# Attention scores with four heads on four row groups of TensorE: operands in two float32r parts, moved inside SBUF

### What does this kernel compute?

```python
q, k, v = split(x @ Wq.T + bq), split(x @ Wk.T + bk), split(x @ Wv.T + bv)
q_stp, k3, v3 = q @ Wqs.T + bqs, k @ Wks.T + bks, v @ Wvs.T + bvs
scores = (einsum('bhqd,bhkd->bhqk', q, k)
          + einsum('bhqc,bhkc->bhqk', q_stp, cross(k3, v3))) * temp
o = einsum('bhqk,bhkd->bhqd', softmax(scores), v)
x = layernorm(x + o @ Wo.T + bo)
x = layernorm(x + relu(x @ W1 + b1) @ W2 + b2)
```

### Which lines change?

Each float32 operand is split in two float32r parts (a 4-byte TensorE type) instead of three of bfloat16. A head gets 32 rows: three products of 8 rows, and 8 rows for the key bias and the maximum (two parts each). Head `hh` of a group stands on rows `32*hh` to `32*hh+31`. A maximum tile is two heads by half of the keys instead of one head by all keys, so that the four matmuls of a step use four different row groups. The loads read the parts from SBUF and write the stacked rows in SBUF; the stores to DRAM are gone. Cut to its core:

```diff
-        q_op = sb("q_op", [P, H // 2, TOK], BF16)
+        q_op = sb("q_op", [P, GROUPS, TOK], F32)
...
-LOAD_DMAS, LOAD_KB_DMAS, SHIFT_DMAS, STORE_DMAS = 4, 2, 2, 6
+LOAD_DMAS, LOAD_KB_DMAS, SHIFT_DMAS = 7, 4, 8
...
-    return [(n // (2 * TILES), n % (2 * TILES) // GH, n % GH ^ 1) for n in range(first, last)]
+    return [(n // (2 * TILES), n % (2 * TILES) // GH, n % GH // 2, 1 - n % 2) for n in range(first, last)]
...
-                    nc.tensor.matmul(bank[:], k_op[rows, 2 * g + pair, c * P:(c + 1) * P],
-                                     q_op[rows, 2 * g + pair, qh * HALF:(qh + 1) * HALF],
+                    rows = rows_of(hh)
+                    nc.tensor.matmul(bank[:], k_op[rows, g, c * P:(c + 1) * P].bitcast(F32R),
+                                     q_op[rows, g, qh * HALF:(qh + 1) * HALF].bitcast(F32R),
...
-                        for kh in range(2):
-                            mm = nc.tensor.matmul(half_of(bank, kh), q_op[r:r + KB, 2 * g + pair, q0:q0 + P],
-                                                  half_of(k_op[r:r + KB, 2 * g + pair], kh), start=True, stop=True)
+                        for n in range(2):
+                            rows = rows_of(first_head + 2 * n)
+                            mm = nc.tensor.matmul(half_of(bank, n), q_op[rows, g, q0:q0 + P].bitcast(F32R),
+                                                  half_of(k_op[rows, g], kh).bitcast(F32R), start=True, stop=True)
...
-                        nc.vector.tensor_reduce(neg_max[:, unit % 2, hh, t:t + 1], bank[:], AX_X, ALU.max,
+                        nc.vector.tensor_reduce(part_max[:, unit % 2, kh, t, first_head::2],
+                                                bank[:].rearrange("p (n k) -> p n k", k=HALF), AX_X, ALU.max,
...
-                        then(nc.gpsimd.tensor_copy(part[0:rows, 0, :], v[:]))
-                        then(nc.gpsimd.tensor_tensor(r, v[:], part[0:rows, 0, :], ALU.subtract))
-                        then(nc.gpsimd.tensor_copy(part[0:rows, 1, :], r))
-                        nc.gpsimd.tensor_tensor(part[0:rows, 2, :], r, part[0:rows, 1, :],
-                                                ALU.subtract).then_inc(S["parts_split"], 1)
+                        then(nc.gpsimd.tensor_copy(upper, v))
+                        nc.gpsimd.tensor_tensor(lower, v, upper, ALU.subtract).then_inc(S["parts_split"], 1)
...
+                        for op, to in enumerate((q_op, k_op)):
+                            for n, which in enumerate(SLOTS[op]):
+                                source = (high if which == HIGH else val)[op]
+                                sp.dma_start(slot_rows(to, n, g), source[heads]).then_inc(group_loaded[g], 16)
+                        sp.dma_start(slot_rows(q_op, REST, g), q_rest[:]).then_inc(group_loaded[g], 16)
...
-                        sp.dma_start(stacked_max[i % 2], max_row[:]).then_inc(S["max_stored"], 16)
-                        sp.wait_ge(S["max_stored"], seg.after("max_stored", (kind, i)))
+                        for part in (HIGH, LOW):
+                            for t in range(HT):
+                                at = GH * (HT * part + t)
+                                sp.dma_start(rest_rows(q_op, MAX_AT_D[part], g, qh * HALF + t * P, P),
+                                             max_row[at:at + GH, :]).then_inc(shift_loaded[i % 2], 16)
```

More of the change, by code:

```diff
@@ L30 @@
 BF16 = mybir.dt.bfloat16
+F32R = mybir.dt.float32r
 ACT = mybir.ActivationFunctionType
@@ L45 @@
 FC = INTER // P
-KM = 6 * HD
-KB = KM + 3
-KS = KB + 3
+HEAD_ROWS = 32
+REST = 3
+KB_AT_D, MAX_AT_D = (0, 1), (2, 3)
+HIGH, LOW = 0, 1
+SLOTS = ((HIGH, HIGH, LOW), (HIGH, LOW, HIGH))
 FIRST_WARMING, WHILE_SPLIT, WARMING, KEEPING_WARM, WHILE_NORM = 8, 5, 10, 4, 22
@@ L81 @@
     "v": {"row": 1},
-    "split": {"split": 1, "pool_step": 3},
-    "split_first": {"split": 1, "dve_step": 3},
-    "store_kb": {"kb_stored": 32},
+    "split": {"split": 1, "pool_step": 1},
+    "split_first": {"split": 1, "dve_step": 1},
     "stage_v": {"staged": 1},
-    "max_split": {"max_split": 1, "dve_step": 3},
-    "max_rows": {"score": 1, "max_stored": 16},
+    "max_split": {"max_split": 1, "dve_step": 2},
+    "max_rows": {"score": 1},
     "resid": {"resid": 16, "resid_bo": 1},
@@ L98 @@
 }
-NAMES = ("score", "row", "pv", "saved", "x", "split", "stored0", "stored1", "stored2", "stored3", "kb_stored", "loaded0", "loaded1", "loaded2", "loaded3",
-         "staged", "max_split", "max_stored", "shift0", "shift1", "resid", "resid_bo", "ln_stats", "ln1", "x1_b2", "out",
+NAMES = ("score", "row", "pv", "saved", "x", "split", "loaded0", "loaded1", "loaded2", "loaded3",
+         "staged", "max_split", "shift0", "shift1", "resid", "resid_bo", "ln_stats", "ln1", "x1_b2", "out",
          "out_stored", "dve_step", "pool_step")
-LOAD_DMAS, LOAD_KB_DMAS, SHIFT_DMAS, STORE_DMAS = 4, 2, 2, 6
+LOAD_DMAS, LOAD_KB_DMAS, SHIFT_DMAS = 7, 4, 8
 KB_AT = 32
@@ L390, in by_tile, with rows_of, slot_rows, rest_rows @@
             return bank.rearrange("p (t d) -> p t d", d=D)
-        def head_rows(hh):
-            return 64 * (hh % 2), hh // 2
+        def rows_of(hh):
+            return slice(HEAD_ROWS * hh, HEAD_ROWS * (hh + 1))
+        def slot_rows(op, n, g):
+            return bass.AP(op, op[n, g, 0:1].offset, [[4 * GROUPS * TOK, GH * HD], [1, TOK]])
+        def rest_rows(op, d, g, at, width):
+            return bass.AP(op, op[4 * d + REST, g, at:at + 1].offset, [[HEAD_ROWS * GROUPS * TOK, GH], [1, width]])
+        def high_of(which):
+            return high[which][:] if which < 2 else kb_parts[:, HIGH]
+        def low_of(which):
+            return val[which][:] if which < 2 else kb_parts[:, LOW]
         block = ctx.enter_context(nc.Block())
@@ L424, in max_pass @@
                     for tile in tiles:
-                        unit, t, hh = tile
-                        r, pair = head_rows(hh)
+                        unit, t, kh, first_head = tile
                         qh, g = divmod(unit % UNITS, GROUPS)
-                        if t == 0 and hh == 1:
+                        if t == 0 and kh == 0 and first_head == 1:
                             wait(pe, group_loaded[g], seg.after(f"loaded{g}", ("load_kb", g)) if unit >= UNITS
@@ L599, in job @@
                         if i == 0:
-                            wait(act, S["parts_split"], seg.base["split"])
+                            for g in range(GROUPS):
+                                wait(act, group_loaded[g], seg.after(f"loaded{g}", ("load_kb", g - GROUPS)))
                         if kind == "q":
@@ L615, in job @@
                         bank = filled((kind, i))
-                        wait(act, S["max_stored"], seg.after("max_stored", (kind, i)) - 16)
-                        nc.scalar.activation(max_row[:], bank[:].bitcast(BF16)[0:GH * 3 * HT, 0:P],
+                        before = (i - 1) % 2
+                        wait(act, shift_loaded[before], seg.after(f"shift{before}", (kind, i - 1)))
+                        nc.scalar.activation(max_row[:].bitcast(F32R), bank[0:2 * GH * HT, 0:P],
                                              ACT.Identity).then_inc(S["score_read"], 1)
@@ L704, in job @@
                         which, half = i
-                        rows = KB_ROWS if which == 2 else P
                         cols = slice(HALF * half, HALF * (half + 1))
-                        v, part, r = val[which][:, cols], parts[which][:, :, cols], rest[0:rows, cols]
+                        v = val[which][:, cols]
+                        upper, lower = high_of(which)[:, cols].bitcast(F32R), low_of(which)[:, cols].bitcast(F32R)
                         source = (("q", half), ("k", 2 * half + 1), ("kbias", 0))[which]
                         dve.wait_ge(S["score_read"], seg.after("score", source))
[L710 to L714, removed]
-                                                ALU.subtract).then_inc(S["parts_split"], 1)
+                        then(nc.vector.tensor_copy(upper, v))
+                        nc.vector.tensor_tensor(lower, v, upper, ALU.subtract).then_inc(S["parts_split"], 1)
                     elif kind == "v":
@@ L723, in job @@
                         buf = i % 2
[L725 removed]
+                        tile = ("max", (i, HT - 1, 1, 0))
                         dve.wait_ge(S["row_read"], seg.after("row", tile))
[L727 to L732, removed]
+                        upper, lower = max_parts[:, HIGH].bitcast(F32R), max_parts[:, LOW].bitcast(F32R)
+                        then(nc.vector.tensor_tensor(neg_max[:], part_max[:, buf, 0], part_max[:, buf, 1], ALU.min))
+                        then(nc.vector.tensor_copy(upper, neg_max[:]))
+                        nc.vector.tensor_tensor(lower, neg_max[:], upper, ALU.subtract).then_inc(S["max_split"], 1)
                     elif kind == "norm":
@@ L816, in job @@
                     if kind == "split":
-                        rows = KB_ROWS if i == 2 else P
```

(95 more changed lines are left out.)

67 lines of the change are left out of this document (28 added, 39 removed).

### Where does the old version spend its time?

The page is one execution under the profiler, slowest core; times in us unless marked ns, Lnnn a source line. Parts: engine busy times, 40 slices in busy tenths (PEclk is TensorE's granted clock), DMA queues, the critical chain, the costliest instruction groups (busy, mean ns, idle before and its releaser), DMA issues.

```text
span 872.5 us, 15489 instructions
## 1 busy us (share of the span) xinstructions
PE 791.9 (91%) x4955; PEld 237.3 (27%) x4957; DVE 714.3 (82%) x924; ACT 616.9 (71%) x1181; POOL 146.0 (17%) x163
## 2 busy tenths in 40 slices
PE   7489999899999999999988999989998999889976
PEld 4012222222322223322322223332232223222323
DVE  7689998898898888898978988889888988988212
ACT  3027878778777877778766887768876787778861
POOL 3000200420020401511020500702020200201021
PEclk9579999999999999999999999999999999999998
DMA  3750000082230000064212000026222000000000
GB/s 114 177 120 2 2 2 14 1 185 43 39 88 3 2 2 2 27 126 102 39 55 39 2 2 3 26 58 134 39 51 52 1 2 3 26 2 2 2 25 12
DMA packets 26130, 35.45 MB, mean 41 GB/s; under 512 B 5376, under 2 KB 14336, under 8 KB 26048
## 3 DMA queue, kind: packets, MB, share of 16 engines
q1 hardware_dynamic: 26048, 34.42, 17.6%
HBM read 18.94 MB, written 15.47 MB: 39 GB/s over the span
## 4 chain that ended last, share of the span: by engine, by line
PE 65%; DVE 18%; ACT 6%; issue 5%; DMA 4%; SPq 1%; POOL 0%; POOLq 0%; ACTq 0%; DVEq 0%
PE pv_bank L449 24%; PE score_bank L418 22%; DVE neg_max L767 12%; PE row_bank L435 7%; ACT probs L638 6%; PE row_bank L545 4%; PE score_bank L538 3%; DMA stacked_max<-max_row 2%; DMA q_op<-stacked_max 1%; PE score_bank L468 1%; PE row_bank L496 1%; DVE max_parts L730 1%; PE score_bank L480 1%; DVE max_parts L728 1%; DVE stats L675 1%
## 5 line engine op out<-in xcount | busy, mean ns | idle before, releaser
L767 DVE TENSOR_REDUCE neg_max<-row_bank 128x1 f32<-128x1024 f32 x512 | 613.2, 1221 | 98.6 <-PE row_bank L435 93.5
L638 ACT ACTIVATE probs<-score_bank 128x512 f32<-128x512 f32 x1024 | 550.7, 599 | 169.6 <-PE score_bank L418 167.1
L435 PE MATMUL row_bank<-k_op,q_op 51*128 51x512 bf16 x1024 | 328.6, 392 | 40.1 <-DVE neg_max L767 27.1
L418 PE MATMUL score_bank<-q_op,k_op 54*128 54x512 bf16 x1024 | 327.9, 383 | 26.2 <-ACT probs L638 14.6
L449 PE MATMUL pv_bank<-probs,v_cur 128*32 128x512 f32 x2048 | 273.6, 606 | 0.7 <-ACT probs L638 0.7
L418 PEld LDWEIGHTS score_bank<-q_op,k_op 54*128 54x128 bf16 x1024 | 74.3, 93 | 343.0 <-ACT probs L638 307.0
L435 PEld LDWEIGHTS row_bank<-k_op,q_op 51*128 51x128 bf16 x1024 | 70.3, 94 | 103.4 <-DVE neg_max L767 87.5
L804 POOL TENSOR_SCALAR rstd<-mean_var 128x4 f32<-128x4 f32 x16 | 3.7, 232 | 432.6 <-DVE mean_var L683 328.9
L449 PEld LDWEIGHTS pv_bank<-probs,v_cur 128*32 128x32 f32 x2048 | 40.3, 108 | 81.8 <-issue 59.7
L545 PE MATMUL row_bank<-wt,hid 128*128 128x128 f32 x256 | 36.2, 286 | 1.2 <-ACT hid L628 0.8
L538 PE MATMUL score_bank<-x1T,wt 128*128 128x512 f32 x64 | 35.2, 639 | 0.0
(11 more groups left out here) (96 smaller groups left out, 391.3 us busy)
## 6 DMA issues: line engine op xcount, KB each, us to landing
q_op<-stacked_q SPq DMA_DIRECT2D x32, 192.0 KB
k_op<-stacked_k SPq DMA_DIRECT2D x32, 192.0 KB
stacked_q<-q_parts SPq DMA_DIRECT2D x16, 192.0 KB, 2.8
stacked_k<-k_parts SPq DMA_DIRECT2D x16, 192.0 KB, 3.0
xT<-x_t SPq DMA_DIRECT2D x4, 512.0 KB, 4.5
stacked_q<-q_parts SPq DMA_DIRECT2D x16, 128.0 KB, 3.0
stacked_k<-k_parts SPq DMA_DIRECT2D x16, 128.0 KB, 3.1
resid_in<-x SPq DMA_DIRECT2D x8, 256.0 KB, 2.7
```

Source lines behind the costliest of these rows:

```text
L418: nc.tensor.matmul(bank[:], k_op[rows, 2 * g + pair, c * P:(c + 1) * P], q_op[rows, 2 * g + pair, qh * HALF:(qh + 1) * HALF], start=True, ...
L435: mm = nc.tensor.matmul(half_of(bank, kh), q_op[r:r + KB, 2 * g + pair, q0:q0 + P], half_of(k_op[r:r + KB, 2 * g + pair], kh), start=True, ...
L638: nc.scalar.activation(probs[:, c % PROBS_RING, hh, :], bank[:], ACT.Exp).then_inc(S["score_read"], 1)
L767: nc.vector.tensor_reduce(neg_max[:, unit % 2, hh, t:t + 1], bank[:], AX_X, ALU.max, negate=True).then_inc(S["row_read"], 1)
```

### What were the times without the change?

| | before |
|---|---|
| time, median of 3 (lowest to highest) | 878.76 us (876.85 to 879.35) |
| profiled execution: its own time, its span | 874.57 us, 872.5 us |
| busy PE (TensorE) / DVE (VectorE) / ACT (ScalarE) | 791.9 / 714.3 / 616.9 us |
| chain that ended last | PE 65%, DVE 18%, ACT 6%, issue 5%, DMA 4% |
| 512 maximum reductions on DVE | 1221 ns each |
| 1024 exponentials on ACT | 599 ns each |

### Did it help?

Slower: a run takes 2.4% more time than it did.

The changed kernel takes 900.95 us (median of 4 runs, 896.25 to 914.84) against 878.51 us: a ratio of 1.024, 95% interval 1.0197 to 1.0283. It is slower, by 2.0 to 2.8%. The profiled execution took 900.61 us, its span is 898.8 us, 26.3 us more than before.

A forecast was written before the change was run, and what follows sets the result against it. TensorE was taken to set the steady pace, with VectorE the next limit. From 878.8 us, 27 us for the middle, 10 us for the last 145 us and 10 us for the opening came off: about 832 us, range 802 to 868 us.

The forecast's parts named there:

- opening and transfer terms: Before the first maxima, 10 us gained; the maxima's eight small transfers replace two hops and stay hidden, at no cost.
- Four matmuls start together instead of in two pairs, and float32r streams as fast as bfloat16, so 0.22 us a step: Steady steps: the second pair's later start falls away, about 0.22 us a step, 110 us for TensorE over 512 steps.
- the limit that it set for VectorE: Steady middle: VectorE's floor about 184 us in each 200 us, so 9 us gained per 200, 27 us in 600.
- The last 145 us: End of the kernel, where maxima run out and scores alone are left to TensorE: 10 us gained.
- TensorE sets the pace in the steady stretch: Steady steps: four matmuls in two pairs, then a 1.12 us float32 product; VectorE idles 0.31 us for the maxima.
- The eight small transfers stay hidden in six steps: Transfers of the maxima: eight small ones replace two hops and should stay hidden in six steps.
- The opening gains 10 us: Before the first maxima: fewer split passes and one hop bring 10 us; eleven issues take part back; 10 us counted.
- The rival that was named: Score and maxima matmuls: several float32r passes, 0.3 us longer a step, end near 1020 us; chance of slower 0.13.
- the other rival: Matmuls: float32r streams at half speed, the main part stays as it is, near 868 us; no chance of its own.

### Why was the prediction wrong?

The forecast was 832 us (802 to 868), faster; the change measured 900.95 us against 878.51 us.

The main cause of the measured outcome is two costs that the change brings with it, together larger than the 40 us that it otherwise gives. The larger is the weight load of float32r: 186 ns where bfloat16 takes 92 ns on the same rows in the same places. With the matmuls reading only the upper halves of the words as bfloat16, and nothing else changed, the kernel took 863.65 us instead of 900.95 us. The second is that a unit's maxima go in eight issues of 0.50 us: sent in two transfers, with float32r kept, the kernel took 880.79 us. With both edits the time was 837.61 us, against 877.55 us for the kernel before beside it. So the gain that the forecast saw in four row groups is there, within the forecast range, once both costs are gone; but that kernel has shortened operands and is not the change, and its closeness to 832 us says nothing for the forecast's sum, whose opening and transfer terms came out otherwise.

**Four matmuls start together instead of in two pairs, and float32r streams as fast as bfloat16, so 0.22 us a step.** Both premises hold, but the step from there to 0.22 us failed: it counted the columns and left out the weight load, which stands in front of them. A matmul takes 501 ns instead of 383 ns, and four that start together hold the next product off for 0.43 us; with bfloat16 on the same rows it is 0.33 us. About 0.11 us a step remain, and where a later pair waits for a score bank that ScalarE has not read, that goes too: a unit of 16 steps with feed-forward jobs went from 25.9 to 25.8 us. The forecast had 3.5 us for it on TensorE, and about 1.2 us (9 us in each 200) behind the limit that it set for VectorE. That limit was never reached: VectorE's wait for TensorE rose from 93.5 to 124.5 us. With the operands read as bfloat16 the unit took 24.4 us. The last 145 us were to give 10 us; the last unit, scores without maxima, took 24.0 us for 21.4.

**TensorE sets the pace in the steady stretch.** This was the forecast's picture of the middle, and it holds in steps with a float32 product. In steps without jobs the pace is a ring: a score matmul is read by ScalarE, whose reading frees a bank for the next, behind which the value products stand, and behind those the next scores. The time of a score matmul is in it twice for each set of value products: from one matmul's start to the value products 0.42 instead of 0.32 us, and from the next one's start to its exponential 0.59 instead of 0.48 us. Two such steps took 2.66 us for 2.45, and a unit with few jobs 23.3 us for 22.1. The prediction had no term for the latency of a matmul. With bfloat16 on the same row groups the unit took 21.9 us.

The Trainium skill, "TensorE: Matmul & The Clock Gate", section "Weight-path perf modes — Fast Weight Load (FWL) and DoubleRow", states that the faster weight load is on when there are 128 weights of a type that isn't FP32, and that it was measured at about twice the speed. The 92 against 186 ns here agree with it if float32r falls under FP32; no run here shows which of the two ways a load went.

**The eight small transfers stay hidden in six steps.** This failed where the queue is held by a store that waits for a norm. At the end of the third batch the maxima, ready at 655.96 us, were first issued at 658.94 us, took 4.45 us of issuing, and let TensorE stand for 1.88 us; the clock then was at 1.2 GHz for 17.1 us. At three such places, and at the end of the second batch, where TensorE also jumps back in its loop, the stands themselves grew by only 3.6 us (7.5 us, for 3.9 us before), but the four units behind them, in which the clock is at half, lost 15.5 us. The forecast priced one wait against another and had no price for what a wait sets off. With the maxima in two transfers and the clock full, three of these units took as long as before within 0.3 us.

That lateness alone can bring the clock down was shown by six more issues in front of the maxima in the kernel before: 47.8 us at half clock, and 902.0 us. That it explains how long the clock stays down isn't shown: behind stands of 2.4 to 2.8 us the kernels with the old layout lost 3.4 us each time, and the kernels with four row groups, behind 1.3 to 3.4 us, 6.8 to 27.3 us. That part of the cause stays open.

**The opening gains 10 us.** The direction was right; the opening gained 3.5 us at the first exponential. The mis-sized term is the issues: eleven in a row took 6.7 us in front of the first maxima, and eight more stood in front of the first scores. With two transfers for the maxima instead of eight the gain was 7.3 us.

The rival that was named, float32r in several passes at 1020 us, did not come about: a matmul less its weight load is 0.3 us with either type. Nor does it stream at half speed, the other rival, near 868 us. The way in which the time did end on the other side wasn't among those named.

### What carries over to other kernels?

When a type or a tile shape changes, price a matmul as its weight load and its columns, each from a row, and ask which waits hold its whole latency; that matmuls start together helps only as far as the load in front of them is no longer. Count the issues of an in-order queue as work on the path wherever something in that queue waits for another engine. A stand of TensorE of one to two microseconds can cost two to three times its length in what follows (2.6, 5.3 and 4.3 us behind 1.40, 1.88 and 1.33 us here), so look at the granted clock behind it before calling it short.

### What did the runs show of the hardware that wasn't expected?

A weight load of 32 rows by 128 columns took 186 ns as float32r and 92 ns as bfloat16 read with a step of two elements; 54 rows of bfloat16 took 93 ns, so the rows made no difference. Four loads on four row groups overlapped (0.18 us each, starting within 0.01 us).

A small transfer from SBUF to SBUF (4 rows of 512 bytes) cost the queue 497 ns to issue at the median; one of 4 rows of 2 KB took 502 ns, so the size made no difference; the two loads of maxima from DRAM before cost 250 ns each.

TensorE's branch back to the start of a loop took 3.3 to 3.8 us in all six kernels, and its branch out of the loop 0.08 us. The branches of the other engines at the same places took 0.04 to 0.06 us. For the last 2.1 to 2.5 us of the branch back TensorE ran no matmul, and its clock fell to half there in every kernel.

How long the clock stays at half behind a stand varied: 17.1 us behind 1.88 us, 3.4 us behind 2.60 us in the kernel before and 27.3 us behind 2.63 us with two transfers at the same boundary, and none behind 1.26 us in the kernel before. With the old layout it was 3.4 us five times out of five behind 2.42 to 2.78 us, though 6.8 us behind 1.38 us and 10.2 us behind 2.98 us near the start. What decides that was not tried.
